# A fused attention-and-FFN kernel: batch 0 in four quarters, the growth term as a rank-3 product, and low parts of four weight pieces formed by TensorE

**Profiler page.** How to read it: one execution, slowest core, us unless ns; L and a number is a source line. 1 busy time by engine, 2 the same in 40 slices (tenths; PEclk the granted TensorE clock), 3 DMA queues, 4 the chain that set the end, 5 groups by cost and what they waited for, 6 DMA issues and landing times.

```text
span 1896.9 us, 21598 instructions
## 1 busy us (share of the span) xinstructions
PE 1821.1 (96%) x8920; PEld 880.9 (46%) x8920; DVE 861.1 (45%) x1028; ACT 579.5 (31%) x727; POOL 353.8 (19%) x374
## 2 busy tenths in 40 slices
PE   2879799999999999999999999999999999999999
PEld 0668444444444444444444444444444444444444
DVE  8859459897438777532216858732200000000000
ACT  6869246434414434211004434411001221200000
POOL 7746213555402212100001212100000000000000
PEclk9999899999999999999999999999999999999999
DMA  7786677877663533343364343324323211222330
GB/s 269 250 297 226 208 277 220 281 237 255 193 190 128 171 146 128 111 139 111 106 194 143 101 161 143 123 90 139 118 88 134 89 66 67 89 94 84 133 124 32
DMA packets 91149, 291.97 MB, mean 154 GB/s; under 512 B 13862, under 2 KB 26150, under 8 KB 83884
## 3 DMA queue, kind: packets, MB, share of 16 engines
q1 hardware_dynamic: 83132, 177.30, 28.4%
q10 hardware_dynamic: 7920, 113.30, 17.0%
HBM read 223.41 MB, written 67.16 MB: 153 GB/s over the span
## 4 chain that ended last, share of the span: by engine, by line
PE 78%; DVE 7%; issue 5%; POOL 5%; ACT 3%; DMA 1%; POOLq 0%; DVEq 0%; ACTq 0%
PE accs L1188 38%; PE accs L1166 37%; POOL W L589 2%; PE accs L1147 2%; POOL X L562 1%; DVE scans L946 1%; POOL DT L589 1%; DVE scans L929 1%; DVE scans L932 1%; DMA xin<-x_in 1%; DVE stats L821 1%; DMA stage<-w_in 1%; POOL scans L558 1%; PE front L1102 0%; POOL total L571 0%
## 5 line engine op out<-in xcount | busy, mean ns | idle before, releaser
L1188 PE MATMUL accs<-DT,W 128*128 128x512 f16 x4096 | 886.7, 379 | 0.0
L1166 PE MATMUL accs<-XT,W 128*128 128x512 f16 x3584 | 776.9, 380 | 1.6 <-ACT XT L699 1.6
L1188 PEld LDWEIGHTS accs<-DT,W 128*128 128x128 f16 x4096 | 400.7, 98 | 487.3 <-issue 6.8
L1166 PEld LDWEIGHTS accs<-XT,W 128*128 128x128 f16 x3584 | 351.2, 98 | 426.5 <-issue 3.3
L990 DVE SCALAR_TENSOR_TENSOR xo<-e,tg,xo 128x512 f32<-128x512 f16 x64 | 48.8, 765 | 632.5 <-ACT e L756 632.5
L748 ACT ACTIVATE DT<-accs,small 128x512 f16<-128x512 f32 x224 | 153.9, 687 | 491.6 <-PE accs L1166 491.1
L756 ACT ACTIVATE e<-accs,small 128x512 f16<-128x512 f32 x64 | 43.9, 686 | 655.9 <-PE accs L1188 655.9
L562 POOL TENSOR_TENSOR X<-X,scans 128x512 f32<-128x512 f32 (+1 forms) x72 | 93.6, 1300 | 469.5 <-DVE scans L949 467.6
L946 DVE RECIPROCAL scans<-front 128x512 f32<-128x512 f32 x48 | 160.8, 3350 | 0.0
L927 DVE SCALAR_TENSOR_TENSOR front<-front,tg,V 128x512 f32<-128x512 f32 (+1 forms) x72 | 48.5, 674 | 121.2 <-ACT front L683 121.2
L589 POOL TENSOR_TENSOR W<-stage,W 128x1024 f16<-128x1024 f32 x41 | 88.4, 2169 | 41.5 <-ACT stage L732 41.4
(11 more groups left out here) (103 smaller groups left out, 953.1 us busy)
## 6 DMA issues: line engine op xcount, KB each, us to landing
W<-parts_dram ACTq DMA_DIRECT2D x54, 2048.0 KB, 9.1
stage<-w_in SPq DMA_DIRECT2D x52, 512.0 KB, 5.5
parts_dram<-W SPq DMA_DIRECT2D x94, 256.0 KB, 5.4
xin<-x_in SPq DMA_DIRECT2D x32, 512.0 KB, 7.3
x_dram<-X SPq DMA_DIRECT2D x32, 512.0 KB, 4.0
xo<-x_dram SPq DMA_DIRECT2D x32, 512.0 KB, 4.3
out<-xo SPq DMA_DIRECT2D x32, 512.0 KB, 9.1
V<-vT_in SPq DMA_DIRECT2D x56, 256.0 KB, 5.4
```

The source lines that it names most:

```text
L1166: mm = nc.tensor.matmul(acc[m % BANKS], W[:, (nb // Q) % 2, part, nb % Q, P * c:P * (c + 1)], XT[:, c, HALF * half:HALF * (half + 1)], sta ...
L1188: mm = nc.tensor.matmul(acc[m % BANKS], W[:, s % 2, part, q, P * c:P * (c + 1)], DT[:, nb, HALF * half:HALF * (half + 1)], start=(nb == 0 ...
```

**Old kernel.**

- Time, median of 3: 1901.22 us
- Profiled execution, its own time: 1898.66 us
- Its span: 1896.9 us
- TensorE busy: 1821.1 us (96%)
- VectorE / ScalarE / GpSimd busy: 861.1 / 579.5 / 353.8 us
- Chain that ended last, by engine: TensorE 78%, VectorE 7%, issue 5%, GpSimd 5%, ScalarE 3%
- Second-layer matmuls (L1188): 4096, 886.7 us busy
- First-layer matmuls of 512 columns (L1166): 3584, 776.9 us busy
- Granted TensorE clock, mean: 0.993

**Task.**

```python
def step(carry, kv_t):            # w, u: one number for each channel
    p, q, o = carry
    kt, vt = kv_t
    no = jnp.maximum(o, u + kt)
    A = jnp.exp(o - no)
    E = jnp.exp(u + kt - no)
    y = (A * p + E * vt) / (A * q + E)
    no2 = jnp.maximum(w + o, kt)
    A2 = jnp.exp(w + o - no2)
    E2 = jnp.exp(kt - no2)
    return ((A2 * p + E2 * vt, A2 * q + E2, no2), y)
...
X = x.reshape(-1, H).astype(jnp.float16)
D = jnp.dot(X.astype(jnp.float32), W0.T) + bias0          # W0: 4096 x 1024
D = jax.nn.gelu(D, approximate=False).astype(jnp.float16)
E = jnp.dot(D.astype(jnp.float32), W1.T) + bias1
...
x = x + jnp.tanh(g_xattn[0]) * wkv(w, u, layernorm(x), ctx_2048)
x = x + jnp.tanh(g_ffn[0]) * ffn(layernorm(x), W0, bias0, W1, bias1)
```

**Change tried.** All four quarters of batch 0 are units of 256 tokens (32 units, where there were 16 of 256 and 8 of 512). The growth term goes into the bank as a product of three float16 rows with a row of times, ahead of the accumulating float32 products with the identity that replace the transposes; VectorE's pass over each row of tokens is gone, GpSimd makes the three parts of w. Twelve units, not eight, are handed out by TensorE ahead of the first FFN group. The low parts of pieces 1, 4, 7 and 10 are formed by TensorE in `front1` and copied by ScalarE. Pieces live at other places, `LAG` is 22 in place of 25, stores to DRAM follow the units, and the second layer norm of quarters 2 and 3 is placed behind each quarter.

```diff
-FIRST = 3 * CB
+FIRST = 4 * CB
...
-LAG = 25
-EARLY = ([(0, nb) for nb in range(LAG)] + [(1, nb) for nb in range(12)] +
-         [x for j in range(NB - LAG) for x in ((0, LAG + j), (1, 12 + 2 * j), (1, 13 + 2 * j))] +
-         [(1, nb) for nb in range(12 + 2 * (NB - LAG), NB)])
+LAG = 22
+HEAD = 2 * LAG - NB
+EARLY = ([(0, nb) for nb in range(LAG)] + [(1, nb) for nb in range(HEAD)] +
+         [x for j in range(NB - LAG) for x in ((0, LAG + j), (1, HEAD + 2 * j), (1, HEAD + 2 * j + 1))])
...
+PAIR_SLOT = (2, 10, 18, 21, 23, 28, 39, 43, 46, 52)
+TOKEN_SLOT = {2: 17, 3: 17, 4: 37, 5: 37, 6: 59, 7: 60}
+CHANNEL_SLOT = {2: 19, 3: 19, 4: 39, 5: 41, 6: 62, 7: 63}
...
+BY_PE = (1, 4, 7, 10,)
...
-                nc.vector.scalar_tensor_tensor(row, grow[:, :], negt[:, T % TILES:T % TILES + 1], row,
-                                               ALU.mult, ALU.add).then_inc(xn_ready, 1)
...
+            def begin_keys(n):
...
+                nc.tensor.matmul(unit_banks(n)[0], wrows[:, P * c:P * (c + 1)], trow[:, off:off + w],
+                                 start=True, stop=False)
+
+            def key_piece(n, T):
+
+                c, j = n % CB, T % QT
+                return nc.tensor.matmul(unit_banks(n)[0][:, P * j:P * (j + 1)], xin[:, T % HT, P * c:P * (c + 1)],
+                                        ident[:, :], start=False, stop=(j == QT - 1))
...
+            def form_low(g):
...
+                for h in range(2):
+                    nc.tensor.matmul(front[1][:, h, :], times, staged[:, HALF * h:HALF * (h + 1)],
+                                     start=True, stop=False)
+                    mm = nc.tensor.matmul(front[1][:, h, :], minus, half_of(g, 0, h), start=False, stop=True)
+                mm.then_inc(low_formed, 1)
...
+            for n in range(2, AHEAD):
+                unit(n)
+                for g in LOW_WITH[n]:
+                    form_low(g)
...
+            scan_part(CB)
             stats_x2(0)
             sums_x2(1)
             offset_x2(0)
             moments(1, 1)
-            offset_x(2)
+            sum_part(CB)
             norm_x2(1)
...
+            for j in range(CB):
+                unit(2 * CB + j)
+                if j == 0:
+                    offset_x(7)
+            stats_x2(4)
+            sums_x2(5)
+            offset_x2(4)
+            moments(1, 5)
+            norm_x2(5)
+            for j in range(CB):
+                unit(3 * CB + j)
```

More of the change, by code:

```diff
@@ L62 @@
 KEY_SLOT = {}
-SECOND, THIRD = LAG - 3, len(EARLY) - 3
+AHEAD = 12
+PAIR_SLOT = (2, 10, 18, 21, 23, 28, 39, 43, 46, 52)
+TOKEN_SLOT = {2: 17, 3: 17, 4: 37, 5: 37, 6: 59, 7: 60}
+CHANNEL_SLOT = {2: 19, 3: 19, 4: 39, 5: 41, 6: 62, 7: 63}
+NORM_SLOT = {4: 8, 5: 11, 6: 20, 7: 24}
 def place_front():
[L67 to L70, removed]
+    for n in range(AHEAD, FIRST):
+        UNIT_SLOT[n] = PAIR_SLOT[(n - AHEAD) // 2]
     at = EXTRA
@@ L288, in piece_block, with half_of, low @@
             return ap[:, c // per, P * (c % per):P * (c % per + 1)]
+        def half_of(g, part, h):
+            ap = piece(g, part)
+            return ap[:, 0, HALF * h:HALF * (h + 1)] if ap.shape[1] == 1 else ap[:, h, :]
+        def low(engine, g):
+            if g in BY_PE:
+                engine.wait_ge(low_ended, BY_PE.index(g) + 1)
+            else:
+                engine.wait_ge(lo_done, ON_POOL[g])
         def stored(engine, g):
-            engine.wait_ge(w_stored[STORE_POS[g] % 8], 32 * (STORE_POS[g] // 8 + 1))
+            engine.wait_ge(w_stored[g % 8], 32 * (g // 8 + 1))
         def parts_to_w(engine, s):
@@ L363, in load_piece @@
                 if n:
-                    sp.wait_ge(lo_done, NB if g < NB + RING2 and g >= NB else g - (RING1 if g < NB else RING2) + 1)
+                    low(sp, NB - 1 if NB <= g < NB + RING2 else g - (RING1 if g < NB else RING2))
                 src = w0[g] if g < NB else w1[g - NB]
@@ L368, in store_piece @@
             def store_piece(g):
[L369 to L372, removed]
+                low(sp, g)
+                if g >= 8:
+                    stored(sp, g - 8)
                 to = parts_dram[g // Q].rearrange("p (a q n) -> p a q n", a=2, q=Q)[:, :, g % Q, :]
@@ L394, in store_out @@
                 sp.dma_start(out[b, s], xo[:, s % 2, :]).then_inc(out_stored[s % 2], 16)
[L397 to L402, removed]
-                load_piece(g)
[L404 to L409, removed]
+            for T in range(HT):
+                load_x(T)
+            load_v(0)
+            load_v(1)
+            load_piece(0)
+            load_v(2)
+            load_v(3)
+            load_piece(1)
+            load_xT(0)
+            load_xT(1)
+            load_piece(2)
+            load_xT(2)
+            load_xT(3)
+            for g in range(3, RING1):
+                load_piece(g)
             for n in range(4, CB):
                 load_xT(n)
[L412 to L415, removed]
-                if n >= 2:
-                    load_xT(n + 6)
-            for g in BEHIND:
-                load_piece(g + RING1)
+            for n in range(FIRST):
+                if n + 4 < FIRST:
+                    load_v(n + 4)
+                if n == FIRST - 1:
+                    load_v(FIRST)
+                if n in (CB - 1, 14, 23):
+                    for i in range(QT):
+                        load_x(HT + QT * (CB - 1, 14, 23).index(n) + i)
+                for g in DONE_AT.get(n, ()):
+                    if g + RING1 < NB:
+                        load_piece(g + RING1)
+                if CB <= n + 6 < 3 * CB or n in (24, 25):
+                    load_xT(n + 6)
+                if n == 3 * CB - 1:
+                    for i in range(3 * CB, 3 * CB + 6):
+                        load_xT(i)
+                if n >= 2:
+                    for g in DONE_AT.get(n - 2, ()):
+                        store_piece(g)
+                if n % 2 and (n - 2) // CB % 2 and n > CB:
+                    store_x2(n - 2)
+            load_v(FIRST + 1)
+            for n in (FIRST - 2, FIRST - 1):
+                for g in DONE_AT.get(n, ()):
+                    store_piece(g)
+            store_x2(FIRST - 1)
             for b in range(B):
@@ L501, in _ @@
                             store_x2(n - 1)
-                        if n == FIRST - 1:
-                            for T in range(TILES, TILES + 2):
-                                load_x(T)
                     for n in UNITS_AT.get(K - 4, ()):
@@ L568, in residual @@
                         pool.wait_ge(scaled, CB * (half - 3))
+                    if c == 1 and half == 3:
+                        pool.wait_ge(low_formed, len(BY_PE))
                     if c > 1:
@@ L612, in _ @@
                 seed(n)
-            for n in range(CB):
-                for g in WITH_UNIT[n]:
+            rstd_of(0, 2)
+            rstd_of(0, 3)
+            for n in range(FIRST):
+                for i, T in POWERS_FIRST.get(n, ()):
+                    rstd_of(i, T)
+                for g in LOW_BEFORE.get(n, ()):
                     lo_piece(g)
+                for i, T in POWERS_BEFORE.get(n, ()):
+                    rstd_of(i, T)
                 residual(n)
-            rstd_of(0, 2)
-            rstd_of(1, 0)
-            rstd_of(1, 1)
-            lo_piece(BEHIND[0])
-            rstd_of(0, 3)
-            for g in BEHIND[1:]:
-                lo_piece(g)
+                for i, T in POWERS_AFTER.get(n, ()):
+                    rstd_of(i, T)
             for b in range(B):
@@ L679, in exps @@
                     act.wait_ge(s_dve0, 6)
-                lack = 1 if b and h else 0
+                lack = h
                 bank = unit_banks(n)[0]
@@ L766, in _ @@
             norm_x(1)
-            for n in range(CB):
+            for n in range(AHEAD):
                 exps(n)
-                for g in WITH_UNIT[n]:
+                for g in END_WITH[n]:
+                    end_piece(g)
+                for g in HIGH_WITH[n]:
                     hi_piece(g)
-            for g in BEHIND:
-                hi_piece(g)
+                if n in (1, 2):
+                    norm_x(n + 1)
             norm_x2(0)
@@ L949, in unit @@
                 nc.vector.tensor_tensor(S_q[:, 0:w], EV, S_q[:, 0:w], ALU.mult).then_inc(y_done, 1)
+            def unit(n):
+                scan_part(n)
+                sum_part(n)
+                last_part(n)
             def centre(half, c):
@@ L1002, in _ @@
             nc.vector.tensor_tensor(uu[:, :], u_, wp[:, :], ALU.add).then_inc(s_dve0, 1)
+            dve.wait_ge(rows_done, 1)
+            nc.vector.tensor_copy(wrows[:, 0:HALF], back[0:3, 0:HT, :].rearrange("p c t -> p (c t)"))\
+                .then_inc(wrows_ready, 1)
             offset_x(1)
@@ L1012, in _ @@
                                            ALU.mult, ALU.add).then_inc(s_dve0, 1)
-            lessen_x(1)
-            dve.wait_ge(s_act0, 4)
-            for n in range(CB):
```

(96 more changed lines are left out.)

358 lines of the change are left out of this document (160 added, 198 removed).

**Forecast.** VectorE's units were taken to set the start of the 512-column groups, near 193 us, some 24 us earlier; less 3 us for boundary waits, clock and DMA, a gain near 21 us gave 1880 us, range 1870 to 1893 us.

**After the run.** Faster: a run takes 0.77% less time than it did.

The changed kernel took 1886.28 us (median of 4 runs, 1885.64 to 1887.30) against 1901.15 us before (4 runs, 1897.96 to 1904.08): a ratio of 0.9923, 95% interval 0.9905 to 0.9940, or 15 us less. One execution of each kernel was profiled; the span of the one of before is 1896.9 us, that of the changed kernel 1884.4 us.

The account below looks back on a forecast made before the run.

Parts of the forecast that it names:

- That the end moves as the start of the 512-column groups moves: Slots behind the first group of 512 columns, at 217.6 us, keep their order, so the end follows this start.
- That TensorE waits for VectorE's units up to that start: Ahead of the 512-column groups, VectorE's scan units feed TensorE, which waits 14.3 us for the growth pass, 10.9 us for scans.
- the 25.2 us of waits for VectorE: TensorE's waits in the kernel before: 14.3 us for the pass that puts in the growth term, 10.9 us for scans.
- That VectorE's units set the new start, near 193 us: Batch 0's last unit ends near 180 us; with a 13 us tail the 512-column groups start some 24 us earlier.
- The price of a unit: On VectorE, reciprocals of neighbouring units start 4.04 us apart, so 32 units take 129 us.
- TensorE's own sum, 187 us from a first group near 54 us: Up to the 512-column groups: 1024 matmuls of 256 columns, about 114 us, plus 19 us of work between them.
- The 19 us: Estimate for TensorE's keys, rank-3 products and second-norm transposes between the matmuls of 256 columns.
- the 3 us taken off at the end of the forecast: Taken from the gain for boundary waits, half-speed clock behind them and denser DMA, leaving near 21 us.
- That the low parts on TensorE give nothing by themselves: Low parts on TensorE fall where it waits and relieve GpSimd; no gain was given to them by themselves.
- That the dropped growth pass saves VectorE time which smaller units partly take back: On VectorE, dropping the pass saves time; smaller units' fixed cost for each element partly takes it back; no size given.
- The tail behind the last unit, put at 13 us: From the last unit to the 512-column groups: 20.2 us before for four tiles, 13 us with two tiles left.
- That the sync and GpSimd queues might delay quarters 2 and 3: Late seeds and loads: 512-column groups start near 222 us, end 1905 us; chance of slower by over 0.2% 0.07.

**Why the prediction was right and where its steps missed.**

The kernel got 15 us faster, 1886.28 us against 1901.15 us, where 1880 us was forecast; the range of 1870 to 1893 us holds it. The main cause is that TensorE hardly waits any more between its first FFN group and the groups of 512 columns: its waits in that stretch fell from 24.9 to 3.1 us. Of these 21.8 us, 5.1 us went to a first group that came later (61.4 us in place of 56.3 us) and 5.0 us to the stretch's longer time of work on TensorE. That leaves 11.7 us, by which the 512-column groups start earlier, at 205.9 us instead of 217.6 us; from there to the end the two profiled executions need nearly the same, 1678.4 and 1679.3 us. With the quarters of batch 0 and their order of work, but the growth term back on VectorE and the low parts back on GpSimd, these waits were 11.6 us; with the growth term alone back they were 11.8 us, with the low parts alone back on GpSimd 3.1 us. So 13.3 us of waits went with the quarters, 8.5 us with the growth term as a product, and none with the low parts.

**That the end moves as the start of the 512-column groups moves: right for this change.** The start moved by 11.7 us and the span by 12.5 us. For more it is doubtful. With the keys of batch 0 by transposes and no growth term the start came another 6.8 us earlier and the time was 1885.6 us (4 runs, 1881.3 to 1890.4). With the exponential of unit 7 (a unit is the scan of 128 channels by 256 tokens) ahead of the high part of a weight piece that lands late, and one low part fewer on TensorE, the start came 3.3 us earlier and the time was 1887.7 us (4 runs, 1885.8 to 1893.4). In the profiled executions TensorE waited 1.1 and 3.85 us for the second load of weight parts, which the changed kernel gets just in time, and 7.6 and 5.3 us for VectorE in batch 1, where the changed kernel waits 4.8 us. The executions of these two kernels lie 8 to 9 us apart, so a gain of 3 us would not be seen in them.

**That TensorE waits for VectorE's units up to that start: misread.** Of the 25.2 us of waits for VectorE that the forecast names, only 2.2 us lie behind the first FFN group. In that stretch of the kernel before TensorE waited longest for GpSimd, 10.8 us for the tokens with their residual and 3.9 us for low parts.

**That VectorE's units set the new start, near 193 us: wrong.** This step missed by 13 us. The price of a unit was right, 4.03 us, but the last unit did not end near 180 us; its reciprocal ended at 191.4 us, since VectorE waited 25.6 us on the way, most of it for ScalarE's exponentials (13.2 us) and TensorE (8.7 us). From 107.4 to 206 us TensorE has no wait at all. The kernel with transposes shows what TensorE's work weighs: VectorE's work was the same, TensorE's between the first group and the 512-column groups was 12.6 us less, and the start came 6.8 us earlier, 1.7 us of that ahead of the first group. But the stretch itself got only 5.1 us shorter, since TensorE's waits there rose from 3.1 to 8.9 us, 4.7 us of them for ScalarE's gelu. So TensorE's own work set the start, with ScalarE close behind it.

**TensorE's own sum, 187 us from a first group near 54 us: mis-sized in two terms, and without a third.** The first group came at 61.4 us. ScalarE's exponential of unit 7 stood behind the high part of a piece whose load landed at 43.4 us, and the last low part on TensorE stood ahead of the last transposes of the second norm; with these two moved the first group came at 58.2 us. And what stands between the FFN groups was put at 19 us. The 1024 matmuls of 256 columns take 111.8 us (64 in 7.0 us, where the forecast took the 7.15 us of a row for them). To these the trace adds 17.0 us for the products of 20 units (0.85 us each), 5.3 us for transposes of X2 (the tokens with their residual), 2.7 us for those of the second norm, 3.1 us of waits, and 4.6 us more, most of it clock at the lower level (the granted clock is 0.91 from 61.4 to 107.4 us and 1.00 behind that). The 19 us were meant for the first three, which are 25.0 us. For waits and clock, 7.7 us here, the sum had no term; the 3 us taken off at the end of the forecast were meant for them.

The cost of a unit is that of float32 products. A transpose of 128 columns takes 0.11 us from start to start; as a product with the identity the same tile takes two instructions, and a unit of two tiles with its rank-3 product 0.85 us, not 0.22 us. The low parts show the rate more cleanly: a float32 product of 512 columns takes 0.86 us at the full clock (two instructions from 30.70 to 31.56 us), the float16 one behind it 0.21 us. The Trainium skill, page "FP8 and Floating Point Precision", section "TensorE Precision Notes", says that true FP32 takes four passes through the array; by that rule the ratio is 4, and the trace agrees with 4.1.

**That the low parts on TensorE give nothing by themselves: wrong in the time, with the cause mostly open.** With them back on GpSimd the kernel took 1896.0 us (10 runs), ratio 0.9978 (0.9963 to 0.9993) to the kernel before against 0.9923 (0.9905 to 0.9940), so 10 us of the 15 hang on them and on how I placed them on GpSimd. The profiled execution, one of the faster ones, accounts for 6 us of span. The first FFN group and the 512-column groups both start 2.0 us later. In this program a weight load may only start when the low part of the piece that used its slot is done; ScalarE awaited three such loads, 4.8 us (two and 3.9 us in the changed kernel), and the exponential of unit 7 behind them came 1.0 us later, but only 0.3 us of this was left when VectorE took up the second norm. The larger part of the 2.0 us is a step of the second norm on GpSimd that stood behind two low parts: VectorE waited 1.44 us for it. Behind the start of the 512-column groups another 3.9 us are lost, 1.1 us of it in a wait for the second load of weight parts and 1.5 us in waits for VectorE in batch 1. What costs the slower executions the rest is not shown. GpSimd was not short of time in total, with 350 us busy of 1884 in the changed kernel.

**That the dropped growth pass saves VectorE time which smaller units partly take back: right in direction, small in size.** With the growth term back on VectorE the 512-column groups started at 205.9 us as well and the time was 1892.7 us, ratio 0.9945 (0.9928 to 0.9961), an interval that overlaps the changed kernel's a little. TensorE had 12.6 us less work there, but its waits rose from 3.1 to 11.8 us and the first FFN group came 2.3 us later. In the profiled execution 3.5 us behind that start went into a wait for the second load of weight parts.

**The tail behind the last unit, put at 13 us: near.** From the end of the last reciprocal to the 512-column groups it is 14.5 us; before, with four tiles of the second norm, it was 20.3 us. The nearness is partly luck: TensorE had work of its own all through these 14.5 us and waited for nothing, so the tail is not what set the start.

**That the sync and GpSimd queues might delay quarters 2 and 3: it did not happen.** Quarters 2 and 3 were ready before TensorE came to them: it had no wait from 107.4 us on.

That the time fell into the range is partly luck, for its limit was the wrong engine: two engines were 6 us apart in the forecast, and each was late by more than that, so the gain at the start was 11.7 us where some 24 us were forecast. Four quarters in the new order of work, with low parts on GpSimd and the growth term on VectorE, took 1896.6 us, ratio 0.9980 (0.9967 to 0.9993): the split has little worth without the relief of the two engines that feed it.

**What to carry to other kernels.**

When two engines bound a stretch within a few per cent, sum both to the same care, with the price of each small instruction from a row of its own kind: a transpose and a product with the identity are not the same instruction for float32. Work taken off an engine is to be judged by what stands behind it in its queue (here a step of the second norm behind two low parts) and not by the engine's busy share: GpSimd was busy for 19% of the span. And before a stage is made to start earlier, look at the loads that are issued at its start: in the kernel before, the second load of weight parts had 18.6 us until it was needed, in the changed kernel 13.5 us, and it took up to 17.3 us where it came late.

**What was not expected of the hardware.**

A float32 product of 512 columns with a full set of 128 rows took two instructions and 0.86 us at the full clock, and the float16 product behind it 0.21 us. At the first FFN group, behind waits of 2.6, 0.5 and 1.1 us, 32 matmuls of 256 columns took 6.1 us from start to start in place of 3.5 us, and the granted clock of the stretches 40 to 60 and 60 to 80 us was 0.76 and 0.84, a mixture of the levels of 1.2 and 2.4 GHz; so a wait of TensorE can cost more than its length. Not every wait does: in the kernel before, 64 matmuls behind a wait of 1.5 us at 91.5 us took 7.0 us, the full rate. The record of the clock is not complete either: in the kernel before it reads 1.00 for the stretches 40 to 60 and 60 to 80 us, though the first 32 matmuls of 256 columns, from 56.3 us on, took 6.4 us. The Trainium skill, page "TensorE: Matmul & The Clock Gate", section "What's actually happening", says that the throttled state is the default and that activity releases it; the trace agrees, since groups from 107 us on, with no waits between them, ran at 1.00 (32 matmuls in 3.5 us). Loads of 2 MB of weight parts took between 8.4 and 13.4 us to land in the changed kernel between 180 and 240 us, and one took up to 17.3 us in another run.
